# New issue orders for TensorE, VectorE and ScalarE in the mixing part of a fused block kernel

**Profiler page.** One profiled execution on the slowest core, in us unless ns is written; L12 is line 12 of the kernel. 1 busy time (PEld: TensorE's weight loads), 2 busy tenths in 40 slices (PEclk: granted clock), 3 DMA queues, 4 the chain that ended last, 5 costly groups with the idle time before them and its releaser, 6 DMA issues. The chain is left out here.

```text
span 800.9 us, 12558 instructions
## 1 busy us (share of the span) xinstructions
PE 720.8 (90%) x3700; PEld 477.4 (60%) x3701; DVE 433.2 (54%) x757; ACT 388.1 (48%) x615; POOL 299.8 (37%) x292
## 2 busy tenths in 40 slices
PE   3966889899897999999979899999999999999990
PEld 1544566677665676766656466666666666656560
DVE  6884568877868577766463533333343333333330
ACT  3653377565846856573624233443443443434330
POOL 5330300000006757470010145555555555555542
PEclk9987899999999999999989999999999999999996
DMA  9620300505123151503249943333333333333422
GB/s 316 229 83 0 132 1 26 210 27 184 38 98 127 28 210 28 184 27 109 106 145 401 363 97 54 58 62 52 53 59 59 52 59 59 52 52 59 58 34 26
DMA packets 42835, 80.52 MB, mean 101 GB/s; under 512 B 5968, under 2 KB 34896, under 8 KB 41520
## 3 DMA queue, kind: packets, MB, share of 16 engines
q1 hardware_dynamic: 26832, 61.23, 21.1%
q0 software_dynamic: 15680, 18.69, 14.8%
q10 hardware_dynamic: 288, 0.15, 0.1%
HBM read 49.51 MB, written 30.55 MB: 100 GB/s over the span
## 5 line engine op out<-in xcount | busy, mean ns | idle before, releaser
L528 POOL DMA_INDIRECT out<-yb,slot_to x71 | 112.6, 1586 | 146.3 <-issue 115.7
L1582 PE MATMUL ps<-ew,xthi 128*128 x568 | 145.8, 379 | 1.4 <-issue 1.4
L1297 DVE SCALAR_TENSOR_TENSOR hh<-ps,gsc,sa 128x512 f32<-128x512 f32 x71 | 53.3, 751 | 152.6 <-ACT sa L806 152.6
L806 ACT ACTIVATE sa<-ps,unx 128x512 f32<-128x512 f32 x71 | 48.8, 688 | 147.3 <-PE ps L1582 147.3
L1459 PE MATMUL ps<-sk,wval 128*128 128x512 f32 x256 | 117.6, 592 | 0.0
L519 POOL DMA_INDIRECT xg<-xn_scratch,slot_from x71 | 70.0, 986 | 83.8 <-PE ps L1378 45.4
L1602 PE MATMUL ps<-ew,hthi 128*128 x568 | 97.2, 273 | 3.0 <-DVE htlo L1304 3.0
L1582 PEld LDWEIGHTS ps<-ew,xthi 128*128 128x128 f16 x568 | 55.6, 98 | 52.9 <-issue 2.1
L1582 PE MATMUL ps<-ew,xtlo 128*128 x284 | 84.5, 379 | 0.0
L491 POOL DMA_INDIRECT slot_scratch<-pay,slot x64 | 73.8, 1153 | 23.7 <-issue 19.5
L1304 DVE TENSOR_TENSOR htlo<-ps,hthi 128x512 f16<-128x512 f32 x71 | 49.1, 691 | 55.1 <-ACT hthi L813 55.1
(11 more groups left out here) (186 smaller groups left out, 1232.9 us busy)
## 6 DMA issues: line engine op xcount, KB each, us to landing
stage<-wexp_in SPq DMA_DIRECT2D x8, 1536.0 KB, 9.0
ew<-ew_scratch SPq DMA_DIRECT2D x16, 768.0 KB, 12.5
ew_scratch<-ehi SPq DMA_DIRECT2D x8, 768.0 KB, 3.3
ew_scratch<-elo SPq DMA_DIRECT2D x8, 768.0 KB, 5.7
x<-x_in SPq DMA_DIRECT2D x8, 512.0 KB, 6.4
xx<-x_in SPq DMA_DIRECT2D x8, 512.0 KB, 3.6
out<-xx SPq DMA_DIRECT2D x8, 512.0 KB, 4.1
xn_scratch<-xq SPq DMA_DIRECT2D x6, 512.0 KB, 3.1
```

The costliest lines, as they stand in the source:

```text
L528: pool.indirect_dma_start(out=out, out_offset=rows_of(slot_to, i), in_=yb[i % YR][:], in_offset=None, compute_op=ALU.add).then_inc(*e_add.one)
L806: act.activation(sa[u][:], ps[:, 3 - 2 * u, :], ACT.Silu, scale=unx[:, bass.ds(i, 1)]).then_inc(*e_sa.one)
L1297: dve.scalar_tensor_tensor(hh[u][:], ps[:, 4 - 2 * u, :], gsc[:, bass.ds(i, 1)], sa[u][:], ALU.mult, ALU.mult).then_inc(*e_h.one)
L1582: last = pe.matmul(ps[:, bank, :], t[u][:, c * P:(c + 1) * P], ew[:, bass.ds(off + (part + w + c * F), F)], start=(c == 0 and n == 0), sto ...
```

**Old kernel.**

| | before |
|---|---|
| time, median of 3 executions | 803.55 us (801.56 to 803.64) |
| the profiled execution, time | 802.76 us |
| its span in the trace | 800.9 us |
| TensorE matmul busy | 720.8 us (90%) |
| VectorE busy | 433.2 us (54%) |
| ScalarE busy | 388.1 us (48%) |
| mean granted TensorE clock | 0.973 |

**Computes.**

```python
xn = layernorm(x)
# time mixing
h = ln1(xn); hh = time_shift(h)
k, v, r = [(h * m + hh * (1 - m)) @ W.T for m, W in ((tm_mk, Wk), (tm_mv, Wv), (tm_mr, Wr))]
y = xn + sigmoid(r) * wkv(k, v) @ Wo.T
# channel mixing
h = ln2(y); hh = time_shift(h)
kk = (h * cm_mk + hh * (1 - cm_mk)) @ Wkey.T          # width 1024
y = y + sigmoid((h * cm_mr + hh * (1 - cm_mr)) @ Wcr.T) * (silu(kk) @ Wval.T)
# experts, top 2 of 8, inner width 512
for e in range(8):
    moe = moe + w_e[:, None] * ((silu(xn @ w1[e].T) * (xn @ w3[e].T)) @ w2[e].T)
out = x + y + moe
```

**Modification.** The orders of the three engines are rewritten: the head, the first period (now written out, so that the loop begins at p = 2) and the repeated period. Some waits move into the functions that need them. Each of the three low halves of an expert signals by itself, and the store waits for all three. The number and kind of computing instructions stay. The core of the diff, first ScalarE with the small edits, then VectorE, then TensorE:

```diff
                     e = p - 1
-                    sp.wait_ge(*w_lo.at(e + 1))
+                    sp.wait_ge(*w_lo.at(3 * (e + 1)))
                     sp.dma_start(ew_d[e * P:(e + 1) * P, 0:EW],
...
@@ -1133,10 +1187,8 @@
             def expert_low(e, k):
 
                 dve.wait_ge(*w_hi.at(3 * e + k + 1))
-                last = dve.scalar_tensor_tensor(elo[:, k, :], stage[:, k, :], scl[:, k:k + 1], ehi[:, k, :],
-                                                ALU.mult, ALU.subtract)
-                if k == 2:
-                    last.then_inc(*w_lo.one)
+                dve.scalar_tensor_tensor(elo[:, k, :], stage[:, k, :], scl[:, k:k + 1], ehi[:, k, :],
+                                         ALU.mult, ALU.subtract).then_inc(*w_lo.one)
...
@@ -1426,6 +1502,9 @@
 
             def gate_product(c):
 
+                if c == 0:
+                    pe.wait_ge(*wst_lo.at(2))
+                    pe.wait_ge(*a_lg.at(NB))
...
+            high_r(1)
+            deltas(1)
             gate_out(5)
-            turned(1, h2t, 0, LG2, LB2)
+            weightings(1)
+            logits(4)
+            norm_turned(7)
+            gate_out(6)
             logits(5)
-            high_r(1)
+            receptance(1)
             high_cr(0)
-            norm_turned(6)
-            deltas(1)
-            weightings(1)
-            gate_out(6)
-            act.wait_ge(*a_tp.at(7))
-            act.wait_ge(*a_st[3].at(2))
+            logits(6)
+            gate_out(7)
+            expert_squares(0)
+            logits(7)
+            first_norm(2)
             high_ck(0)
-            logits(6)
-            norm_turned(7)
-            receptance(1)
-            gate_out(7)
-            logits(7)
-
-            for p in range(1, NB + 2):
+            gates(0)
+            key(0, 0)
+            turned(0, ht, 2, LG1, LB1)
+            key(0, 1)
+            second_norm(1)
+            high_k(2)
+            key(0, 2)
+            high_v(2)
+            expert_high(0, 0)
+            high_r(2)
+            key(0, 3)
+            turned(1, h2t, 1, LG2, LB2)
+            deltas(2)
+            key(0, 4)
+            expert_high(0, 1)
+            zero_slots()
+            key(0, 5)
+            key(0, 6)
+            high_cr(1)
+            weightings(2)
+            high_ck(1)
+            receptance(2)
+            expert_high(0, 2)
+            route_exp(0)
+            key(0, 7)
+
+            for p in range(2, NB + 2):
                 n, a, c, e = p + 1, p, p - 1, p - 1
                 if there(n):
                     first_norm(n)
                 if there(c):
                     gates(c)
+                    key(c, 0)
                 if there(n):
                     turned(0, ht, n, LG1, LB1)
...
+                    high_k(n)
+                if p == 3:
+                    counts_out()
+                if p in (1, 2):
+                    route_exp(p - 1)
+                if there(c):
+                    key(c, 3)
+                if there(a):
+                    second_norm(a)
+                if there(c):
+                    key(c, 4)
+                if there(e):
+                    expert_high(e, 0)
                 if there(a):
                     turned(1, h2t, a, LG2, LB2)
                 if there(n):
                     deltas(n)
                     high_r(n)
-                    weightings(n)
-                if p in (1, 2):
-                    route_exp(p - 1)
                 if there(c):
-                    key(c, 4)
                     key(c, 5)
+                if there(e):
+                    expert_high(e, 1)
+                    expert_high(e, 2)
+                if p == NB - 2:
+                    table_in()
                 if there(a):
                     high_cr(a)
+                if there(c):
...
```

```diff
+            norm_spread(5)
             norm_out(4)
-
-            norm_spread(5)
-            norm_out(5)
+            norm_spread(6)
             residual(0)
             second_spread(0)
-            norm_spread(6)
+            norm_out(5)
             shift_one(1)
             mix_k(1)
-            mix_v(1)
             norm_out(6)
             low(MK, 1, flo[0], fhi[0])
+            mix_v(1)
             mix_r(1)
             shift_two(0)
             low(MV, 1, flo[1], fhi[1])
+            norm_spread(7)
+            norm_out(7)
+            low(MR, 1, flo[0], fhi[0])
+            summed(0)
             mix_cr(0)
-            summed(0)
-            low(MR, 1, flo[0], fhi[0])
-            norm_spread(7)
+            weighted(1)
+            received(1)
             low(CMR, 0, clo[1], chi[1])
             mix_ck(0)
-            weighted(1)
-            norm_out(7)
-            received(1)
-            dve.wait_ge(*a_tp.at(5))
-            dve.wait_ge(*a_st[4].at(1))
-            low(CMK, 0, clo[0], chi[0])
-
...
+            shift_one(2)
+            mix_k(2)
+            expert_scale(0)
+            mix_v(2)
+            low(MK, 2, flo[0], fhi[0])
+            low(MV, 2, flo[1], fhi[1])
+            mix_r(2)
+            route_pick(0)
+            shift_two(1)
+            low(MR, 2, flo[0], fhi[0])
+            summed(1)
+            mix_cr(1)
+            expert_low(0, 0)
+            low(CMR, 1, clo[1], chi[1])
+            expert_low(0, 1)
+            mix_ck(1)
+            weighted(2)
+            received(2)
+            low_ck(1)
+            expert_low(0, 2)
+
+            for p in range(2, NB + 2):
                 n, a, c, f, e = p + 1, p, p - 1, p - 2, p - 1
                 if there(f):
                     gated(f)
-                if p == NB + 1:
-                    x_dve(0, 0)
+                if p == NB - 1:
+                    route_rows()
+                if p == 2:
+                    route_pick(1)
+                if p == NB:
+                    late_scales()
...
                     route_both()
-                if p == 3:
-                    route_gain(1)
+                    route_gain(0)
                 if p == 4:
                     route_slots()
                 if there(n):
                     shift_one(n)
-                if there(n):
+                    mix_v(n)
                     mix_k(n)
-                if there(n):
-                    mix_v(n)
                     low(MK, n, flo[0], fhi[0])
+                if there(e):
+                    expert_top(e)
                 if there(n):
                     mix_r(n)
+                if there(e):
+                    expert_scale(e)
+                if p == NB + 1:
+                    x_dve(0, 0)
+                if p == 3:
+                    route_bases()
                 if there(n):
                     low(MV, n, flo[1], fhi[1])
-                if there(e):
-                    expert_top(e)
-                if p == 3:
-                    route_bases()
+                if p == NB - 1:
+                    early_scales()
                 if there(a):
                     shift_two(a)
+                if p == NB:
+                    scales(E - 1)
+                if there(a):
                     mix_cr(a)
+                if p == 5:
+                    route_experts()
                 if there(e):
-                    expert_scale(e)
-                if there(a):
-                    summed(a)
+                    expert_low(e, 0)
                 if there(n):
                     low(MR, n, flo[0], fhi[0])
-                if p == 1:
-                    route_pick(0)
-                if p == 2:
-                    route_gain(0)
+                if there(e):
+                    expert_low(e, 1)
+                    expert_low(e, 2)
+                if there(a):
+                    low(CMR, a, clo[1], chi[1])
+                    mix_ck(a)
+                    summed(a)
                 if there(n):
                     weighted(n)
                 if there(a):
-                    low(CMR, a, clo[1], chi[1])
-                    mix_ck(a)
-                if p == 5:
-                    route_experts()
-                if p == NB - 1:
-                    route_rows()
-                    for k in range(E - 3):
-                        scales(k)
-                if p == NB:
-                    scales(E - 3)
-                    scales(E - 2)
+                    low_ck(a)
                 if there(n):
                     received(n)
-                if there(e):
-                    expert_low(e, 0)
-                if there(a):
-                    low(CMK, a, clo[0], chi[0])
-                if there(e):
-                    expert_low(e, 1)
-                    expert_low(e, 2)
-                if p == NB:
...
```

```diff
@@ -1472,54 +1553,69 @@
 
             norm_turn(0)
             first_turn(0)
-            pe.wait_ge(*const_ok.at(N_CONST))
-            pe.wait_ge(*const_ld.at(2))
+            norm_turn(1)
             norm_gate(0)
-            norm_turn(1)
+            key_product(0)
+            value_product(0)
             norm_back(0)
-            pe.wait_ge(*wst_lo.at(1))
```

(231 more changed lines are left out.)

23 lines of the change are left out of this document (6 added, 17 removed).

**Forecast.** TensorE was taken to set the pace until about 430 us; gains of 13 us (head), about 11 (periods) and 3 (end) took 803.5 less 27 to 776.5, taken as 778 us, 8 in 10 between 767 and 794.

**After the run.** The kernel now needs 5.0% less time.

The changed kernel takes 762.46 us (median of 6 executions, 760.8 to 765.46), against 803.38 us for the kernel before (6 executions, 801.56 to 804.54): a ratio of 0.950 with a 95% interval of 0.948 to 0.952, or 41 us.

The account below looks back on a forecast made before the run.

Parts of the forecast that it names:

- TensorE as the bound, and its gaps as the gain: Until about 430 us TensorE sets the pace; the change can only take its gaps and the low clock around them.
- The chain of the head: 50 to 100 us: value product waits 4.59 us for VectorE, itself waiting 8.28 us for h2t, its turn behind the key product.
- Half of 26.6 us for the head, 13 us: Head, 50 to 100 us: of 26.6 us of TensorE idle time and low-clock loss, half was expected back, 13 us.
- Squares and maxima of the experts' weights, 14.2 us: Repeated period: TensorE's waits of 7.1 us for maxima and 7.1 us for squares should both go.
- Less 3.5 us for later received rows: Repeated period: later weighting, receptance and received rows may return some 0.5 us in each of seven periods, leaving about 11 us.
- The end, 3 us: End of the mixing part: the 4.1 us wait for uu stands behind routing arithmetic that moves; about 3 us back.
- Experts "as long" as before: Expert part behind the mixing blocks: starts as much earlier as the mixing stretch shortens, and stays as long.
- The strongest other way, 811 us: ScalarE's load wait stalls the head, periods gain received-row waits: 21 us new waits against 13 gain, about 811 us; slower 0.08.

**Why the prediction was right in kind and too small.**

The main cause of the 41 us: TensorE, which sets the pace, lost 29.8 us of idle time and ran the same 3700 matmuls in 11.0 us less, which goes with a clock that fell less often behind the gaps (mean granted clock 0.973 to 0.987). Nothing was removed from the work. Stretch by stretch, the forecast and the measured gain are 13 and 19.3 us up to output product 1 (the head), 11 and 14.1 us in the six periods behind it, 3 and 4.0 us from there to the first expert product (the end), nothing and 3.4 us in the experts; together 27 and 40.8 us. From 776.5 us the forecast then rounded up to 778. About half comes from the head: with the new head and first period in front of the old loop the kernel took 783.05 us, 20.5 us less. Most of the other half comes from the loop (the repeated period): with the old head and first period in front of the new loop it took 785.72 us, 17.8 us less.

- **TensorE as the bound, and its gaps as the gain.** Right. Both halves were gained separately and add up to 38.3 of the 41 us, and the first expert product starts 37.4 us earlier (448.3 to 410.9 us).
- **The chain of the head.** Right as a mechanism: the second turn (a transpose of block 0, eight matmuls on TensorE) behind the key product held up VectorE, and VectorE the value product. With this turn alone moved ahead in the kernel before, VectorE's wait for h2t went from 8.28 to 1.53 us and the time to 795.73 us, 8.9 us less; put back alone in the changed kernel it gave 768.90 us, 6.4 us more, of which the head's stretch in the trace shows 5.4 us.
- **Half of 26.6 us for the head, 13 us.** This is the step that failed most. The 26.6 us were TensorE's idle time between 50 and 100 us (16.3 us) and the low clock of the same 50 us (10.3 us), and half of them was taken off without a row that showed a new gap. Between the output products of blocks 0 and 1 the time fell from 51.9 to 32.2 us, 19.7 us, and TensorE is idle for only 2.1 of these 32.2 us, at a clock of 1.00 instead of 0.80. The turn alone gives 7.7 us of this; the rest came with the other moves of the three engines, which no run divides. The 26.6 us were themselves a little high, because the low clock was counted over idle time too: with the twelve more matmuls that the changed kernel runs in this stretch set against it, an estimate from its busy time (34.5 us before, 30.1 after, about 2.5 of them for the twelve) gives some 7 us for the clock. A new gap did come ahead of this stretch, which the forecast did not have: in the changed kernel the key product of block 0 waits 2.97 us (0.88 before) and starts at the low clock.
- **Squares and maxima of the experts' weights, 14.2 us.** Right as a mechanism. With these three steps and two products moved, in the kernel before, the time was 786.08 us, 17.4 us less, with no wait for either in the six periods. That is more than the 14.2 us of waits, because the sum left out the clock: TensorE's busy time in these periods fell by 2.9 us there and by 2.5 us in the changed kernel. (The new order issues the squares three steps earlier and puts two keys in between; the forecast counted two steps and one key.)
- **Less 3.5 us for later received rows.** Too much. TensorE waits for them twice in the changed kernel, 1.5 us in all, and 1.1 us for the second norm. The six periods gave 14.1 us where 11 us were taken for the whole loop; with only the squares, sums, maxima and two products moved they gave 17.0 us, so the loop does pay something for its other moves, and less than was taken off.
- **The end, 3 us.** The routing arithmetic was rightly seen in front of uu, the gated result that TensorE waits for: put back alone in the changed kernel, it brought a wait of 6.68 us and 8.4 us of time. The stretch up to the first expert product gained 4.0 us, but only 2.1 us of it are idle time: the wait of 4.1 us is gone, and ahead of the first expert product TensorE now waits 2.8 us for the low half of gathered rows, where it was idle for 1.3 us before. The other 1.9 us are busy time: before, the matmuls behind the wait, from 414.4 to about 419.8 us, ran at the low clock, which the sum had left out. That 3 us came out near 4.0 is in part luck.
- **Experts "as long" as before.** They took 3.4 us less, and no term had this. The order there is unchanged. In one trace of each kernel that stretch took 349.2 to 350.8 us in the four kernels with the new loop in front (the changed kernel, the two with one step put back, the old head with the new loop), 351.6 us with the squares, sums and maxima moved, and 352.6 to 355.7 us in the three with the old loop; what moves it was not isolated.
- **The strongest other way, 811 us:** ScalarE, which now waits for the first expert's load ahead of the last router steps, stalls the head, and each period ends with a wait for the received rows. It did not come: TensorE is idle for 2.1 us in the head's 32.2 us and for 3.5 us in the six periods.

On the clock: before, in the stretch between the output products of blocks 0 and 1, it was at 0.50, the lower of the two levels (1.2 and 2.4 GHz), in each of the 5-us windows from 55, 70 and 80 us, which follow idle times of 4.8, 4.6 and 3.3 us before a matmul. It fell again, to 0.52 in the window from 415 us, behind the wait of 4.1 us for uu that ended at 414.41 us:

```profile
55.00:60.00 5.00, 2.76 (x7) 2.19 (x8) 3.60 (x7) 2.50 (x5) 0.00 (x0) 0.50 0.31 105
...
70.00:75.00 5.00, 5.00 (x14) 3.44 (x12) 1.98 (x3) 0.00 (x0) 0.00 (x0) 0.50 0.00 0
...
80.00:85.00 5.00, 5.00 (x12) 3.43 (x11) 4.93 (x7) 1.56 (x2) 4.59 (x6) 0.50 0.00 0
...
410.00:415.00 5.00, 0.90 (x5) 0.59 (x4) 4.35 (x4) 0.55 (x1) 0.00 (x0) 0.79 0.19 79
415.00:420.00 5.00, 5.00 (x17) 4.18 (x16) 1.23 (x1) 1.07 (x2) 0.00 (x0) 0.52 1.03 351
...
414.41 1.97 PE L1440 MATMUL ps<-id,uu 128*128 128x128 f32 x8 [4.10 <-DVE uu L1103]
```

The Trainium skill, page "TensorE: Matmul & The Clock Gate", Part 1, says that the throttled state is the default and that activity releases it; the windows of the head agree with that, with 0.50 behind those idle times and 1.00 throughout the changed kernel's stretch.

**What to carry to other kernels.**

In a list of steps per engine, look for the step whose input is late only because its producer stands behind another one on its engine: here a few moved lines (one turn; the squares, sums and maxima of the experts' weights with two products) gave 8.9 and 17.4 us by themselves. Count with each gap of TensorE both the wait and the lower clock behind it, and the clock only for the time in which the engine works. Here the whole sum of the named gaps, 26.6, 14.2 and 4.1 us, would have been 44.9 us, and 41 us came back; the factor of a half on the first of them had no row behind it. In this kernel the doubt belonged into the range, not into such a factor; one kernel does not show that it is so elsewhere.

**What was not expected of the hardware.**

A gap can cost more than the list of waits says, because the clock falls behind it. Behind the 4.1 us of waiting for uu TensorE's busy time in that stretch was 1.9 us longer than in the changed kernel, and behind the 6.68 us of the run with the arithmetic put back it was 2.0 us longer: about the same for both waits. The granted clock of a whole window overstates it, because the low clock costs nothing while the engine is idle. The length of the gap alone does not tell whether the clock falls. A gap of 3.02 us in the kernel before, behind 25 us without idle time, left the clock at 1.00; one of 2.97 us in the changed kernel, behind a stretch with much idle time (2.57 us busy in the 5 us from 15 us), was followed by 0.50. First the gap and its window in the kernel before, then in the changed kernel:

```profile
253.74 1.48 PE L1469 MATMUL ps<-squares,ones 128*128 128x256 bf16 x12 [3.02 <-ACT squares L673]
250.00:275.00 25.00, 20.69 (x89) 14.50 (x87) 17.94 (x25) 18.18 (x21) 19.51 (x19) 1.00 0.08 22
...
24.76 0.77 PE L1443 MATMUL ps<-fhi,whi 128*128 128x512 f32 x1 [2.97 <-DVE flo L1060]
25.00:30.00 5.00, 5.00 (x12) 3.87 (x13) 4.96 (x11) 1.53 (x1) 3.41 (x3) 0.50 0.93 345
```

The changed kernel still reaches output product 0 only 0.4 us later than the kernel before, but with 96 matmuls behind it instead of 109, so this does not show that the low clock there is free.
